# Transposing the adjacency on VectorE instead of TensorE in a four-layer graph network

## The diff under test

The adjacency is loaded in runs of 128 values, with 32 rows of each run in one group of 32 partitions, by four DMAs per graph (sixteen for the first graph); x and the output go in four DMAs each as well. VectorE transposes all 32x32 blocks of a graph in one instruction and no longer reduces the rows. TensorE's transposes of the adjacency go. The first aggregation has adjT as its stationary operand and x with a column of ones as its moving one, so that it gives nodes on partitions and the row sums; VectorE adds epsilon times x on the way out of PSUM, and TensorE transposes that result (flip) to the form that the hidden products read. ScalarE reads adjT once more for the column sums, and GpSimd's product of epsilon and x goes. The order of the first loads and of the first iteration is another.

```diff
@@ tiles and loads
-        adjn_both = sb("adjn_both", [P, 2, NB, NODES])
+        adjn_both = sb("adjn_both", [P, 2, RUNS, P])        # RUNS = 512 // 32, Q = 32, QB = 4
...
-        xin = per("xin", [P, NB, D])
+        xin = per("xin", [P, NB, D + 1])                    # column D is set to 1.0 once
...
             def load(q, s, g):
-                sp.dma_start(adjn[s][:, :, :], graph(adj, g)).then_inc(adj_in[q][s], 16)
-                sp.dma_start(xin[q][s][:, :, :], graph(x, g)).then_inc(x_in[q][s], 16)
-
-            sp.dma_start(con[:, :], consts).then_inc(con_in, 16)
...
+                for a in range(QB):
+                    sp.dma_start(adjn[s][part(a), :, :], runs(g, a)).then_inc(adj_in[q][s], 16)
+                load_x(q, s, g)                             # four DMAs, 32 partitions each
+
+            def first_block(b):
+
+                for a in range(QB):
+                    sp.dma_start(adjn[0][part(a), b:RUNS:NB, :],
+                                 runs(0, a)[:, b:RUNS:NB, :]).then_inc(adj_block_in[b], 16)
+
+            load_x(0, 0, 0)
+            for b in range(NB):
+                first_block(b)
             with nc.allow_non_contiguous_dma(reason="vectors of at most 512 values, once"):
                 sp.dma_start(epsc[:, :], row(l0_eps, 1)).then_inc(eps_in, 16)
+                sp.dma_start(con[:, :], consts).then_inc(con_in, 16)
+                for dst, src in l0_loads[:2]:
+                    sp.dma_start(dst, src).then_inc(l0_in, 16)
                 load(0, 1, 1)
...
             def store(g, pair, s):
                 sp.wait_ge(y_sb, 4 * (2 * pair + s + 1))
-                sp.dma_start(graph(out, g), yout[s][:, :, :]).then_inc(y_out[s], 16)
+                for a in range(QB):
+                    sp.dma_start(rows(out, g, a), yout[s][part(a), :, :]).then_inc(y_out[s], 16)
@@ TensorE: transpose_adjacency, neighbours0 and self0 go
+                def aggregate(s, half):
...
+                    b = pieces(aggregate_bank(s, half))
+                    for i in (2 * half, 2 * half + 1):
...
+                        for j in range(NB):
+                            last = mm(b[:, i - 2 * half, :], adjT[q][s][:, j, i * P:(i + 1) * P],
+                                      xin[q][s][:, j, :], start=(i == 2 * half and j == 0),
+                                      stop=(i == 2 * half + 1 and j == NB - 1))
+                    last.then_inc(agn_ps, 1)
+
+                def flip(s):
...
+                    pe.wait_ge(agn_sb, 2 * a(s))
+                    for i in range(NB):
+                        last = tp(flip_bank(s)[:, i * P:(i + 1) * P], agn[s][:, i, :], ident)
                     last.then_inc(agg_ps, 1)
@@ TensorE: order
-                for j in range(NB):
-                    if one and two_:
-                        neighbours1(0, j)
-                for j in range(NB):
-                    if one and early[0] + j < NB:
-                        transpose_adjacency(0, early[0] + j)
-                    if one and two_:
-                        neighbours1(1, j)
+                if one and two_:
+                    for v in range(2):
+                        for j in range(NB):
+                            neighbours1(v, j)
...
                     project1(0)
-                for j in range(NB):
-                    if one:
-                        if j >= early[1]:
-                            transpose_adjacency(1, j)
-                        neighbours0(0, j)
-                    if one and two_ and j == 1:
+                if one:
+                    aggregate(0, 0)
+                    aggregate(0, 1)
+                    if two_:
                         project1(1)
-                if one:
-                    self0(0)
-                    for j in range(NB):
-                        neighbours0(1, j)
-                    self0(1)
+                    if isinstance(t, int) and t == 0:
+                        flip(0)
+                        hidden(0, 0)
+                        hidden(0, 1)
+                        hidden(0, 2)
+                    aggregate(1, 0)
+                    if not (isinstance(t, int) and t == 0):
+                        flip(0)
+                    aggregate(1, 1)
...
-                    for k in range(HB):
-                        hidden(0, k)
+                    if not (isinstance(t, int) and t == 0):
+                        hidden(0, 0)
+                        hidden(0, 1)
+                    flip(1)
+                    if not (isinstance(t, int) and t == 0):
+                        hidden(0, 2)
+                    hidden(0, 3)
@@ ScalarE: copies of adjT out of PSUM become column sums of adjT
-                        act.wait_ge(tr_ps, 4 * (2 * t + s) + j + 1)
-                        A(adjT[q][s][:, j, :], bank[j % 2][:, :], ACT.Identity,
-                          accum_out=sums[q][:, 1, s, j:j + 1]).then_inc(adjT_sb, 1)
...
+                        A(junk[j % 2][:, :], adjT[q][s][:, j, :], ACT.Identity,
+                          accum_out=sums[q][:, 1, s, j:j + 1]).then_inc(colsum_sb, 1)
...
+                if one and not two_:
+                    neighbours0(0)
+                    column_sums(0)
+                    hidden(0, (0, 1, 2))
+                    column_sums(1)
+                    neighbours0(1)
+                    hidden(0, (3,))
+                elif one:
+                    neighbours0(0)
+                    column_sums(1)
+                    hidden(0, (0, 1))
+                    neighbours0(1)
+                    hidden(0, (2, 3))
@@ VectorE
-                if one:
-                    for s in range(2):
-                        if isinstance(t, int) and t == 0:
-                            dve.wait_ge(adj_half_in, 16)
-                        dve.wait_ge(adj_in[q][s], 16 * h + 16)
-                        V.tensor_reduce(sums[q][:, 0, s, :], adjn[s][:, :, :], AX.X, ALU.add).then_inc(rowsum_sb, 1)
+                def turn(s):
+
+                    dve.wait_ge(adj_in[q][s], 16 * QB * (h + 1 if q or s else h))
+                    V.transpose(adjT[q][s][:, :, :].rearrange("p k (b a c) -> p a b k c", b=NB, a=QB),
+                                adjn[s][:, :, :].rearrange("p (a b) (k c) -> p a b k c", b=NB, c=Q)).then_inc(adjT_sb, 1)
...
+                def aggregate(s, half):
...
+                    V.tensor_copy(sums[q][:, 0, s, 2 * half:2 * half + 2], b[:, :, D]).then_inc(rowsum_sb, 1)
+                    V.scalar_tensor_tensor(out=agn[s][:, 2 * half:2 * half + 2, :],
+                                           in0=xin[q][s][:, 2 * half:2 * half + 2, 0:D], scalar=epsc[:, 0:1],
+                                           in1=b[:, :, 0:D], op0=ALU.mult, op1=ALU.add).then_inc(agn_sb, 1)
+
+                if isinstance(t, int) and t == 0:
+                    for b in range(NB):
+                        turn_first(b)
+                    turn(1)
+                elif one:
+                    turn(0)
+                    turn(1)
...
                 if one and two_:
                     l1_residual(0)
+                    aggregate(0, 0)
+                    aggregate(0, 1)
                     l1_residual(1)
+                    aggregate(1, 0)
+                    aggregate(1, 1)
                     l1_stats()
@@ GpSimd
-                if one:
-                    for s in range(2):
-                        pool.wait_ge(x_in[q][s], 16 * h + 16)
...
-                        G.tensor_tensor(wide(ex[s][:, :, :]), wide(xin[q][s][:, :, :]),
-                                        epsc[:, 0:1].to_broadcast([P, NB * D]), ALU.mult).then_inc(ex_sb, 1)
```

More of the change, by code:

```diff
@@ L20 @@
 NB = NODES // P
+Q = 32
+QB = P // Q
+RUNS = NODES // Q
 HB = HID // P
@@ L133, in build @@
         scal = [sb(f"scal_{q}", [P, 3, 2, NB]) for q in range(2)]
-        ex = two("ex", [P, NB, D])
-        xb = ex
+        xb = two("xb", [P, NB, D])
+        agn = two("agn", [P, NB, D])
+        junk = two("junk", [P, NODES])
         aggT = two("aggT", [P, NODES])
@@ L202, in build @@
         con_in = sem("con_in")
-        adj_half_in = sem("adj_half_in")
+        adj_block_in = [sem(f"adj_block_in_{b}") for b in range(NB)]
         eps_in = sem("eps_in")
         l0_in = sem("l0_in")
+        rest_in = sem("rest_in")
         weights_in = sem("weights_in")
@@ L218, in build @@
         rAj_sb = sem("rAj_sb")
-        tr_ps = sem("tr_ps")
+        agn_ps = sem("agn_ps")
         agg_ps = sem("agg_ps")
@@ L244, in build @@
         adjT_sb = sem("adjT_sb")
+        colsum_sb = sem("colsum_sb")
+        agn_sb = sem("agn_sb")
         yT_sb = sem("yT_sb")
@@ L260, in build @@
         ones_sb = sem("ones_sb")
+        unit_sb = sem("unit_sb")
         setup_dve = sem("setup_dve")
@@ L353, in rows_bank, with aggregate_bank, flip_bank, pieces @@
             return bank[6 + s if one else 3 + s]
+        def aggregate_bank(s, half):
+            return bank[half if s == 0 else (6, 4)[half]]
+        def flip_bank(s):
```

(147 more changed lines are left out.)

19 lines of the change are left out of this document (5 added, 14 removed).

## The computation

```python
neighbor_sum = einsum('bnm,bmd->bnd', adj, x)            # layer 0: the first aggregation
agg = epsilon * x + neighbor_sum
h   = silu(rmsnorm(agg @ W1 + b1, rms_weight))           # 128 -> 512
x   = layernorm(x + h @ W2 + b2)                         # 512 -> 128
d   = (adj.sum(-1) + 1e-5) ** -0.5                       # layer 1: row sums
x   = layernorm(x + (d * adj * d) @ (x @ W) + bias)
...                                                      # layer 2: 25 joints of each graph, five groups
# layer 3: column sums and row sums, s = rsqrt(d) where d != 0
A_norm = rsqrt(adj.sum(1))[:, None] * adj * rsqrt(adj.sum(2))[None, :]
x   = layernorm(x + softplus(xn @ W_self + (I - A_norm) @ xn @ W_neigh))
```

## Where the time went without the edit

| what | value |
|---|---|
| time before, median of three (lowest to highest) | 514.3 us (509.24 to 514.57) |
| span of the profiled execution (its own time is given as this span) | 511.5 us |
| TensorE matmul busy | 469.8 us, 92% |
| VectorE busy | 366.1 us, 72% |
| ScalarE busy | 257.0 us, 50% |
| GpSimd busy | 285.2 us, 56% |
| chain that ended last | TensorE 77%, VectorE 15%, issue 3%, DMA 2%, ScalarE 2% |
| mean granted TensorE clock | 0.969 |

### Its profile

How to read it: one execution, slowest core, us unless ns; L and a number is a source line. 1 busy time by engine, 2 the same in 40 slices (tenths; PEclk the granted TensorE clock), 3 DMA queues, 4 the chain that set the end, 5 groups by cost and what they waited for, 6 DMA issues and landing times.

```text
span 511.5 us, 8732 instructions
## 1 busy us (share of the span) xinstructions
PE 469.8 (92%) x2880; PEld 358.3 (70%) x2880; DVE 366.1 (72%) x1203; ACT 257.0 (50%) x470; POOL 285.2 (56%) x395
## 2 busy tenths in 40 slices
PE   3989699999999999999999999999999999998890
PEld 2548366886589666986589766896589766895680
DVE  1135944976787868976788858976789758977665
ACT  3284238417853378417843378516853278516032
POOL 1146535942886448941877438942777428942522
PEclk9998999999999999999989999999989999999695
DMA  7606000600033001600024001500025001000011
GB/s 244 163 1 206 0 2 1 205 2 1 0 119 131 0 2 42 206 1 0 0 85 161 0 0 41 205 0 0 0 58 188 0 0 41 0 0 1 1 41 42
DMA packets 32588, 28.02 MB, mean 55 GB/s; under 512 B 4025, under 2 KB 24630, under 8 KB 32566
## 3 DMA queue, kind: packets, MB, share of 16 engines
q1 hardware_dynamic: 32566, 27.75, 17.0%
HBM read 23.55 MB, written 4.19 MB: 54 GB/s over the span
## 4 chain that ended last, share of the span: by engine, by line
PE 77%; DVE 15%; issue 3%; DMA 2%; ACT 2%; POOL 1%; SPq 0%; POOLq 0%; ACTq 0%; DVEq 0%
PE bank L492 11%; PE bank L612 11%; PE bank L526 10%; PE bank L480 9%; PE bank L555 6%; PE bank L473 5%; PE bank L720 4%; PE bank L509 3%; PE bank L535 3%; PE bank L624 3%; PE bank L701 3%; DVE x L1071 2%; DVE hT L1066 2%; PE bank L588 2%; DMA adjn_both<-adj 2%
## 5 line engine op out<-in xcount | busy, mean ns | idle before, releaser
L555 PE MATMUL bank<-w,hT 128*128 128x128 f32 x512 | 67.1, 281 | 1.4 <-ACT hT L889 1.4
L480 PE MATMUL bank<-adjT,x1s 128*128 128x512 f32 (+2 forms) x144 | 61.3, 547 | 4.5 <-DVE x1s L1232 4.5
L526 PE MATMUL bank<-aggT,w 128*128 128x512 f32 x128 | 63.8, 621 | 0.3
L555 PEld LDWEIGHTS bank<-w,hT 128*128 128x128 f32 x512 | 62.4, 196 | 1.8 <-ACT hT L889 1.8
L492 PE MATMUL bank<-adjT,xin 128*128 128x512 f32 x128 | 63.1, 606 | 0.0
L889 ACT ACTIVATE hT<-hT,rmsc 128x512 f32<-128x512 f32 x64 | 42.7, 714 | 37.7 <-DVE hT L1066 37.6
L612 PE MATMUL bank<-vs,adjT 128*128 128x128 f32 x512 | 61.4, 275 | 0.0
L612 PEld LDWEIGHTS bank<-vs,adjT 128*128 128x128 f32 x512 | 59.2, 192 | 0.1
L473 PEld LDWEIGHTS bank<-con,adjn_both 128*128 128x128 f32 x256 | 33.3, 149 | 35.8 <-issue 26.4
L847 ACT ACTIVATE hT<-bank,b1c 128x512 f32<-128x512 f32 x64 | 46.3, 723 | 19.4 <-PE bank L526 19.4
L812 ACT ACTIVATE adjT<-bank 128x512 f32<-128x512 f32 x64 | 37.8, 593 | 31.1 <-PE bank L473 31.1
(11 more groups left out here) (145 smaller groups left out, 975.3 us busy)
## 6 DMA issues: line engine op xcount, KB each, us to landing
adjn_both<-adj SPq DMA_DIRECT2D x15, 1024.0 KB, 7.7
xin<-x SPq DMA_DIRECT2D x16, 256.0 KB, 7.9
out<-yout SPq DMA_DIRECT2D x16, 256.0 KB, 2.3
adjn_both<-adj SPq DMA_DIRECT2D x2, 512.0 KB, 5.6
gw<-L_gnn_W SPq DMA_DIRECT2D x1, 640.0 KB
gw<-L_gnn_W SPq DMA_DIRECT2D x5, 128.0 KB
w<-L_gnn_W SPq DMA_DIRECT2D x2, 256.0 KB, 7.2
con<-shape_constants SPq DMA_DIRECT2D x1, 332.5 KB, 3.0
```

Of the source, the lines that this page charges most:

```text
L480: last = mm(bank[3 + s][:, lo * P:hi * P], x1s[r][s][:, j, :], adjT[r][s][:, j, lo * P:hi * P], start=(j == 0), stop=(j == NB - 1))
L526: mm(hidden_bank(s, k)[:, :], w1[:, k * P:(k + 1) * P], aggT[s][:, :], start=True, stop=True).then_inc(hid_ps, 1)
L555: last = mm(b[:, i * P:(i + 1) * P], hT[s][:, k, i * P:(i + 1) * P], w2[:, k, :], start=(k == 0 and i == 0), stop=(k == HB - 1 and i == NB ...
```

## On the chip

The kernel now needs 5.6% more time.

The changed kernel takes 540.16 us (median of four, 538.31 to 545.48) against 512.99 us before (median of four, three of which gave the 514.3 us above): a ratio of 1.0555, 95% interval 1.0507 to 1.0602. It is slower by 27 us, outside the predicted range of 500 to 523 us.

The account below looks back on a forecast made before the run. TensorE leads a steady iteration through layer 3's products and aggregations, VectorE from layer 1's statistics on. From 514.3 us, minus 2 over seven pairs, plus 4 at start and last store, gives 516; predicted 515 us, between 500 and 523.

Parts of the forecast that it names:

- TensorE was to give up about 3.2 us per pair: Steady iterations: TensorE loses 32 adjacency transposes per pair, 3.5 us; 22 us over seven pairs, little expected to reach the end.
- The transposes were taken at the cost of the row sums: VectorE trades row sums, 2.2 us a graph, for transposes of the same size, taken at the same cost.
- The statistics were forecast 2.8 us later in the iteration: Layer 1's statistics wait for the last aggregation: 3.5 us later behind the second projection, which itself comes 0.7 us earlier.
- VectorE's idle 1.75 and 0.89 us there absorb most of it: Steady iteration: VectorE's idle times absorb most of the statistics' 2.8 us delay, since ScalarE now ends its work earlier.
- the rest of the chain is unchanged: Steady iteration: apart from the mostly absorbed 2.8 us delay of layer 1's statistics, the chain stays as before.
- net gain of 0.3 us per pair: Steady iterations: what remains per pair after the delay is mostly absorbed, 2 us over seven pairs.
- The strongest slower case of the prediction: Delay not absorbed beyond 1.75 us: 1.05 us lost per pair, plus 4 us at the ends, 526 us; slower by over 1%: 0.28.
- The start was forecast to lose 2.5 us: Start: 20 issues of about 0.5 us precede epsilon, VectorE's first evacuation waits for the second graph, ScalarE puts column sums first.
- The last part: End of the kernel: the last store as four issues costs 1.5 us.

## Review

### Why the prediction was wrong

The main cause: the change put the four evacuations of the new aggregation ahead of layer 1's statistics in VectorE's fixed order, so that the statistics came 2.7 us later in each steady iteration. With the statistics alone put back ahead of the last two, the kernel took 510.91 us instead of 540.16 (ratio to before 0.9917, interval 0.9872 to 0.9962). Conversely, five instructions of 0.6 us whose results nothing reads, put ahead of the statistics in the kernel before, made it 532.89 us (ratio 1.0420, interval 1.0345 to 1.0495).

What was right. TensorE was to give up about 3.2 us per pair; it reached its wait for x2, layer 2's input, 3.1 us earlier. The transposes were taken at the cost of the row sums: VectorE transposes a graph in 2.25 us, as long as it summed its rows. The Trainium skill, on "VectorE: DVE Perf Modes", in "The three transpose paths", says that VectorE transposes only within 32x32 blocks. No run here tests that limit; the re-arranged load supplies the rest of the transpose. The statistics were forecast 2.8 us later in the iteration; GpSimd's first step behind them starts 19.2 us into it instead of 16.6 us (320.92 - 301.70; 302.27 - 285.71), so 2.7 us later.

The step that failed: "VectorE's idle 1.75 and 0.89 us there absorb most of it ... the rest of the chain is unchanged", with a net gain of 0.3 us per pair. The 0.3 us has no working behind it: 2.8 us less 1.75 and 0.89 us leaves a loss of 0.16 us. The first half of the step held: VectorE's idle time at those two places (1.75 and 1.10 us in the iteration compared here) is used up against statistics 2.7 us later. The second half, the unchanged rest of the chain, failed. The statistics also start GpSimd's fixed chain, which ends in layer 3's reciprocal root, and VectorE needs that root for the output, which stands in its order ahead of hg, layer 2's hidden values, for which TensorE waits. In the kernel before, the root was ready 1.07 us before VectorE took it, and the output step came 27.5 us into the iteration with no wait; now the root is ready 2.8 us later and the step comes at 29.4 us after a wait of 1.00 us. VectorE's own share of this delay is a part of x2 that took 0.87 us longer while GpSimd's sum of x and a bias ran beside it. Taking that 1.2 us sum out of the GpSimd chain brought the kernel from 540.16 to 526.28 us; moving it to another place within the chain brought nothing (541.14 us), though the 0.87 us went there too: GpSimd's chain decides. So the shortest steady iteration takes 58.8 us instead of 57.4, and the seven together lost 18.2 us instead of gaining 2.

The strongest slower case of the prediction, 526 us, had the delay that isn't absorbed, but only 1.05 us of it per pair and nothing for the clock. TensorE, idle at its wait for x2 for up to 3.19 us per iteration, fell from 2.4 to 1.2 GHz (granted clock 0.50), and in some iterations a second time; these took up to 61.4 us. The Trainium skill, on "TensorE: Matmul & The Clock Gate", in "What's actually happening", says that the half clock is the default and that activity releases it; the trace agrees, with 0.50 behind the wait and 1.00 later. But filling that wait with matrix products did not bring the time back (543.56 us, from 532.54 to 552.13): the clock held for some 11 us and in some iterations fell later. How the 18.2 us split between order and clock is not settled. At the pace of the shortest iteration the seven would lose 1.4 us each, 9.7 us together; the rest lies in longer iterations, most of them at lower granted clocks (down to 0.92). With the statistics put back, an iteration at full clock took 54.7 us, 2.7 us less than before the change, but the clock losses stayed: the mean granted clock of its executions was 0.920 to 0.955, against 0.960 to 0.969 in the kernel before and 0.905 to 0.923 in the changed one.

The start was forecast to lose 2.5 us and lost 5.8 between the two profiled executions, of which some 3 us can be chance (the same first iteration without the change ended at 54.33 us in one execution and at 51.56 in another). The mechanism was the forecast one, VectorE holding the first evacuation until the second graph had come: TensorE idled 10.9 us, and putting the evacuation first brought 3.7 us of it back. The rest was not taken apart. The last part lost 2.5 us where 1.5 was forecast.

### What to carry to other kernels

When work moves to an engine with a fixed order, follow every engine that waits for what now comes later, not that engine alone: an off-path engine with a long serial chain (here GpSimd, 50% busy) may have a slack of only one microsecond. If a saved piece of TensorE's work only lets it arrive earlier at a wait, the gain is nil, and the idle time can cost clock. Before giving up such a change, look for a place in the order where the new work fits into idle time: here the same instructions, with two of the evacuations behind the statistics, took 29 us less (510.91 us, level with the 511.88 us of the kernel before on the same chip).

### What the runs showed of the hardware

VectorE's second x2 instruction took 1.21 us instead of 0.35 while GpSimd's sum ran beside it; with the sum elsewhere both took 0.60 us together. The Trainium skill, on "SBUF — State Buffer", in "Who interferes with whom", says that VectorE and GpSimd share a pair of ports which one instruction holds to its end; the trace agrees, since the instruction ended at 203.37 us, with the sum:

```profile
202.06 1.22 POOL L1400 TENSOR_TENSOR xb<-xin,b 128x512 f32<-128x512 f32 x1
```

TensorE's clock also fell where TensorE had not idled for more than 0.2 us at a time. In the slowest execution (518.10 us) of the kernel with the statistics put back, one iteration went through layer 2's products of 50 columns and the sums of one column, and then ran at half clock for 17 us (a table of stretches: start and end, length, busy time and instructions of PE, PEld, DVE, ACT, POOL, granted clock, DMA share, GB/s):

```profile
137.40:142.80 5.40, 5.20 (x28) 3.61 (x28) 4.91 (x18) 5.40 (x11) 5.09 (x9) 1.00 0.01 2
142.80:152.00 9.20, 9.20 (x41) 8.06 (x41) 5.21 (x14) 4.89 (x7) 7.80 (x11) 0.53 0.30 59
152.00:160.00 8.00, 8.00 (x39) 8.00 (x40) 4.41 (x13) 0.72 (x1) 3.07 (x7) 0.50 0.67 123
```

In five of the seven iterations of the kernel before the granted clock was 1.00 throughout, with the same products in them. What tips it was not found.
